# Three columns, two key tiles and the end of layer 1: four edits to a hybrid of attention and a two-way scan

**Profiler page.** One profiled execution on the slowest core, in us unless ns is written; L12 is line 12 of the kernel. 1 busy time (PEld: TensorE's weight loads), 2 busy tenths in 40 slices (PEclk: granted clock), 3 DMA queues, 4 the chain that ended last, 5 costly groups with the idle time before them and its releaser, 6 DMA issues.

```text
span 6761.2 us, 96884 instructions
## 1 busy us (share of the span) xinstructions
PE 6008.6 (89%) x31264; PEld 2684.7 (40%) x31264; DVE 4774.2 (71%) x10293; ACT 3865.5 (57%) x8102; POOL 3717.7 (55%) x2405
## 2 busy tenths in 40 slices
PE   6999988996699998899769999789967999979996
PEld 1222226663122222666412222266632222226663
DVE  6888827775788882777567888377747888827774
ACT  1777764444177776444417777644441777764444
POOL 0888863334088886333408888633340888853334
PEclk6999989997599998999759999999975999989997
DMA  2455440000145544000014554400001455530000
GB/s 53 100 110 109 106 91 0 0 0 2 49 105 109 108 106 87 0 0 0 1 51 103 111 109 106 87 0 0 0 18 40 103 110 111 106 78 0 0 0 13
DMA packets 76190, 386.23 MB, mean 57 GB/s; under 512 B 16232, under 2 KB 29424, under 8 KB 32880
## 3 DMA queue, kind: packets, MB, share of 16 engines
q0 software_dynamic: 46080, 335.56, 23.5%
q1 hardware_dynamic: 29808, 46.81, 2.5%
HBM read 12.96 MB, written 8.39 MB: 3 GB/s over the span
## 4 chain that ended last, share of the span: by engine, by line
PE 61%; DVE 9%; ACT 8%; POOL 8%; issue 6%; DMA 5%; SPq 1%; ACTq 0%; POOLq 0%; DVEq 0%
PE PS L496 10%; PE PS L523 9%; PE PS L473 9%; POOL AR L997 5%; DVE SM L1159 5%; PE PS L594 3%; PE PS L718 3%; PE PS L625 3%; PE PS L646 3%; PE PS L622 3%; DMA AR<-AR 3%; PE PS L590 2%; PE PS L627 2%; PE PS L630 2%; DMA XH<-AR 2%
## 5 line engine op out<-in xcount | busy, mean ns | idle before, releaser
L1159 DVE TENSOR_REDUCE SM<-PS 128x1 f32<-128x512 f32 x4096 | 2532.8, 681 | 528.5 <-PE PS L473 528.3
L799 ACT ACTIVATE AR<-PS,SM 128x512 f32<-128x512 f32 x4096 | 2484.8, 688 | 672.2 <-PE PS L523 570.5
L473 PE MATMUL PS<-KST,QST 96*128 96x512 f16 x3072 | 1300.4, 426 | 79.2 <-DMA QST<-QS 75.8
L997 POOL TENSOR_TENSOR AR<-AR 128x2048 f32<-128x2048 f32 x272 | 1274.3, 4685 | 19.4 <-POOL AR L997 0.5
L523 PE MATMUL PS<-QST,KST 98*128 98x512 f16 x3072 | 1142.0, 387 | 105.2 <-ACT AR L799 104.7
L496 PE MATMUL PS<-AR,XT 128*32 128x512 f32 x8192 | 1099.8, 609 | 14.2 <-ACT SM L784 14.2
L997 POOL TENSOR_TENSOR XH<-XH,AR 128x2048 f32<-128x2048 f32 x272 | 1055.8, 3882 | 68.1 <-ACT AR L799 48.5
L523 PEld LDWEIGHTS PS<-QST,KST 98*128 98x128 f16 x3072 | 288.7, 98 | 1123.2 <-ACT AR L799 918.7
L830 ACT ACTIVATE AR<-PS 128x262 f32<-128x262 f32 x256 | 99.5, 389 | 927.3 <-PE PS L594 927.3
L473 PEld LDWEIGHTS PS<-KST,QST 96*128 96x128 f16 x3072 | 304.7, 99 | 632.8 <-DVE SM L1159 375.4
L1025 POOL TENSOR_TENSOR AR<-AR,QS 128x256 f32<-128x256 f32 x256 | 224.8, 878 | 577.5 <-DVE AR L1286 577.5
(11 more groups left out here) (206 smaller groups left out, 9104.1 us busy)
## 6 DMA issues: line engine op xcount, KB each, us to landing
AR<-AR POOLq DMA_DIRECT2D x160, 1024.0 KB, 7.0
XH<-AR POOLq DMA_DIRECT2D x160, 1024.0 KB, 7.0
KST<-AR SPq DMA_DIRECT2D x48, 256.0 KB, 5.5
QST<-QS SPq DMA_DIRECT2D x288, 32.0 KB, 1.9
X<-x SPq DMA_DIRECT2D x16, 512.0 KB, 5.7
out<-X SPq DMA_DIRECT2D x4, 2048.0 KB, 6.3
SM<-QS SPq DMA_DIRECT2D x96, 32.0 KB, 1.9
QST<-convw_bc SPq DMA_DIRECT2D x8, 256.0 KB, 7.7
```

Of the source, the lines that this page charges most:

```text
L473: mm(PS[:, c % NM, :], QST[t % 3][0:QROWS, h, 128 * qs:128 * qs + 128], KST[0:QROWS, h, kg * 512:kg * 512 + 512], start=True, stop=True).t ...
L799: A(PR[:, (t * NK + kt) % SLOTS, h, :], PS[:, SCORES + (t * UNITS + u) % NS, :], ACT.Exp, scale=SC[:, 2:3]).then_inc(probs_ready, 1)
L997: g_.tensor_tensor(ACCP[t % 2], ACCP[t % 2], probs, ALU.add).then_inc(pool_added, 1)
L1159: v.tensor_reduce(MX[t % 2][:, h * 4 + qs, kg:kg + 1], PS[:, PLACE["max", t, n] % NM, :], AX.X, ALU.max).then_inc(wide_done, 1)
```

**Starting point.**

| what | value |
|---|---|
| time, median of 3 | 6754.93 us (6751.14 to 6769.71) |
| profiled execution: its own time, and its span | 6763.11 us, 6761.2 us |
| busy: PE, DVE, ACT, POOL | 89%, 71%, 57%, 55% of the span |
| attention, 200 to 900 us: granted clock; PE, DVE, ACT, POOL busy | 1.00; 680.4, 558.3, 543.8, 593.1 us |
| router, 1544 to 1590 us: granted clock; PE, DVE, ACT, POOL busy | 0.50; 21.3, 23.2, 18.7, 12.6 us |
| GpSimd's first DMA issue of three query tiles in a row (XH, AR, XH) | 484.27, 583.07, 683.30 us |
| first batch, router: RY's reciprocal ends, last logits' matmul ends | 1529.7, 1588.8 us |

**Reference program.**

```python
x = x + conv_attention(group_norm(x))            # softmax(q k^T / sqrt(32)) v, projected
t = tokens(x)
h_f = mamba(layer_norm(t), fwd); h_b = mamba(layer_norm(t)[reversed], bwd)[reversed]
t = t + h_f + h_b                                # each: (yg * rsqrt(mean(yg*yg) + eps) * norm_w) @ out_proj
n = layer_norm(t)
p = softmax(n @ router_w + router_b)             # top 2, rescaled to sum 1
t = t + sum_k top_p[k] * (n @ expert_w[k] + expert_b[k])
```

**Modification.**

- TensorE sums key tile 31 alone; 27 and 30 go to GpSimd, which has 21 key tiles (20 adds).
- AR is 16 columns longer, and its accumulators begin at column 12291 in place of 12288.
- Between the scan and the experts the scaling by RY and both residual sums are two scaled adds a chunk on VectorE, in place of 8 scalings a group on ScalarE and 2 adds a group on GpSimd. The normalisation goes from VectorE to ScalarE, with a bias of minus mean times rstd.
- All chunks' logits lie in PSUM bank 4 and are added to the router's bias at once.

```diff
-PE_TILES = [27, 30, 31]
+PE_TILES = [31]
...
-        AR = sb("AR", [128, 16384])
+        AR = sb("AR", [128, 16400])
...
-        SUMS = [AR[:, 12288:16384], XH[:, 3:T + 3]]
+        SUMS = [AR[:, 12291:16387], XH[:, 3:T + 3]]
...
@@ TensorE
-                    pe.wait_ge(e1_norm, (b * NG + j + 1) * (GROUP + 1))
+                    pe.wait_ge(tn_act, (b * NG + j + 1) * GROUP)
...
-                    if j >= 2:
-                        pe.wait_ge(e2_dve, b * NG + j - 1)
-                    for n in range(GROUP):
-                        i = mm(PS[:, 4 + j % 2, NE * n:NE * n + NE], XN[:, GROUP * j + n, :], Wr[:, :], start=True, stop=True)
+                    for c in range(GROUP * j, GROUP * j + GROUP):
+                        i = mm(PS[:, 4, NE * c:NE * c + NE], XN[:, c, :], Wr[:, :], start=True, stop=True)
...
@@ ScalarE
-                def scaled(j):
-
-                    for c in range(GROUP * j, GROUP * j + GROUP):
-                        for d in range(2):
-                            A(HO[:, d, c, :], HO[:, d, c, :], ACT.Copy, scale=RY[:, d, c:c + 1]).then_inc(ho_scaled, 1)
...
+                def normalised_tokens(j):
+
+                    act.wait_ge(e1_norm, (b * NG + j + 1) * 2)
+                    if j >= 2:
+                        act.wait_ge(e2_turned, b * NG + j - 1)
+                    for n in range(GROUP):
+                        c = GROUP * j + n
+                        A(TN[j % 2][:, n, :], XT[:, c, :], ACT.Identity, scale=S32[1][:, c:c + 1], bias=S32[2][:, c:c + 1]).then_inc(tn_act, 1)
...
                 for j in range(NG + 2):
-                    if j < NG:
-                        scaled(j)
-                    if 1 <= j <= NG:
-                        deviation(j - 1)
                     if j >= 2:
                         turned_copy(j - 2)
+                    if j < NG:
+                        deviation(j)
+                    if 1 <= j <= NG:
+                        normalised_tokens(j - 1)
...
@@ GpSimd
-                for j in range(NG):
-                    pool.wait_ge(ho_scaled, (b * NG + j + 1) * 2 * GROUP)
...
-                    g_.tensor_tensor(h0, h0, h1, ALU.add).then_inc(tokens_added, 1)
-                    pool.wait_ge(tokens_added, (b * NG + j) * 2 + 1)
...
-                    g_.tensor_tensor(xt, xt, h0, ALU.add).then_inc(tokens_added, 1)
...
@@ VectorE
-                    dve.wait_ge(tokens_added, (b * NG + j + 1) * 2)
-                    for c in range(GROUP * j, GROUP * j + GROUP):
+                    mine = (b * NG + j) * 4 * GROUP
+                    for d in range(2):
+                        for n in range(GROUP):
+                            c = GROUP * j + n
+                            if d == 1:
+                                dve.wait_ge(e1_stats, mine + n + 1)
+                            v.scalar_tensor_tensor(out=XT[:, c, :], in0=HO[:, d, c, :], scalar=RY[:, d, c:c + 1], in1=XT[:, c, :],
+                                                   op0=ALU.mult, op1=ALU.add).then_inc(e1_stats, 1)
+                    for n in range(GROUP):
+                        c = GROUP * j + n
+                        dve.wait_ge(e1_stats, mine + GROUP + n + 1)
                         v.bn_stats(STE[:, c, :], XT[:, c, :]).then_inc(e1_stats, 1)
...
-                    for n in range(GROUP):
-                        c = GROUP * j + n
-                        v.tensor_scalar(TN[j % 2][:, n, :], XT[:, c, :], MVE[:, c, 0:1], S32[1][:, c:c + 1],
-                                        ALU.subtract, ALU.mult).then_inc(e1_norm, 1)
...
-                    v.tensor_tensor(LG[0][:, GROUP * j:GROUP * j + GROUP, :], PS[:, 4 + j % 2, 0:NE * GROUP].rearrange("p (c e) -> p c e", e=NE),
-                                    Br[:, :].unsqueeze(1).to_broadcast([128, GROUP, NE]), ALU.add).then_inc(e2_dve, 1)
...
+                    v.scalar_tensor_tensor(out=S32[2][:, cols], in0=MVE[:, cols, 0], scalar=-1.0, in1=S32[1][:, cols],
+                                           op0=ALU.mult, op1=ALU.mult).then_inc(e1_norm, 1)
...
+                dve.wait_ge(e2_logits, (b + 1) * NG)
+                v.tensor_tensor(LG[0], PS[:, 4, 0:NE * NK].rearrange("p (c e) -> p c e", e=NE),
+                                Br[:, :].unsqueeze(1).to_broadcast([128, NK, NE]), ALU.add).then_inc(e2_dve, 1)
```

More of the change, by code:

```diff
@@ L303, in hybrid_kernel @@
         e_act = sem("e_act")
-        ho_scaled = sem("ho_scaled")
-        tokens_added = sem("tokens_added")
         e1_stats = sem("e1_stats")
@@ L308, in hybrid_kernel @@
         e1_norm = sem("e1_norm")
+        tn_act = sem("tn_act")
         e2_turned = sem("e2_turned")
@@ L893, in _ @@
                 A(RY.rearrange("p d c -> p (d c)"), SSQ.rearrange("p d c -> p (d c)"), ACT.Sqrt, bias=EPS[:, 0:1], scale=1.0 / DI).then_inc(e_act, 1)
-                act.wait_ge(e_dve, b * E_DVE + 1)
-                def scaled(j):
-                    for c in range(GROUP * j, GROUP * j + GROUP):
-                        for d in range(2):
-                            A(HO[:, d, c, :], HO[:, d, c, :], ACT.Copy, scale=RY[:, d, c:c + 1]).then_inc(ho_scaled, 1)
                 def deviation(j):
-                    act.wait_ge(e1_stats, (b * NG + j + 1) * 2 * GROUP)
+                    act.wait_ge(e1_stats, (b * NG + j + 1) * 4 * GROUP)
                     A(S32[1][:, GROUP * j:GROUP * j + GROUP], MVE[:, GROUP * j:GROUP * j + GROUP, 1], ACT.Sqrt, bias=EPS[:, 0:1]).then_inc(rstd_act, 1)
+                def normalised_tokens(j):
[5 more added lines that the diff above has]
+                        A(TN[j % 2][:, n, :], XT[:, c, :], ACT.Identity, scale=S32[1][:, c:c + 1], bias=S32[2][:, c:c + 1]).then_inc(tn_act, 1)
                 def turned_copy(j):
@@ L1068, in _ @@
                         half((b + 1) * NK - left, NK - 1 - left, d, left)
-                for j in range(NG):
-                    pool.wait_ge(ho_scaled, (b * NG + j + 1) * 2 * GROUP)
-                    group = lambda a: a.rearrange("p c n -> p (c n)")
-                    h0, h1 = [group(HO[:, d, GROUP * j:GROUP * j + GROUP, :]) for d in range(2)]
-                    g_.tensor_tensor(h0, h0, h1, ALU.add).then_inc(tokens_added, 1)
-                    pool.wait_ge(tokens_added, (b * NG + j) * 2 + 1)
-                    xt = group(XT[:, GROUP * j:GROUP * j + GROUP, :])
-                    g_.tensor_tensor(xt, xt, h0, ALU.add).then_inc(tokens_added, 1)
                 for c in range(NK):
@@ L1337, in statistics @@
                 def statistics(j):
-                    dve.wait_ge(tokens_added, (b * NG + j + 1) * 2)
-                    for c in range(GROUP * j, GROUP * j + GROUP):
+                    mine = (b * NG + j) * 4 * GROUP
[9 more added lines that the diff above has]
+                        dve.wait_ge(e1_stats, mine + GROUP + n + 1)
                         v.bn_stats(STE[:, c, :], XT[:, c, :]).then_inc(e1_stats, 1)
-                    wait_alone(dve, e1_stats, (b * NG + j) * 2 * GROUP + GROUP)
+                    wait_alone(dve, e1_stats, mine + 3 * GROUP)
                     for c in range(GROUP * j, GROUP * j + GROUP):
@@ L1350, in normalise @@
                     v.reciprocal(S32[1][:, cols], S32[1][:, cols]).then_inc(e1_norm, 1)
-                    dve.wait_ge(e1_norm, (b * NG + j) * (GROUP + 1) + 1)
-                    if j >= 2:
-                        dve.wait_ge(e2_turned, b * NG + j - 1)
-                    for n in range(GROUP):
-                        c = GROUP * j + n
-                        v.tensor_scalar(TN[j % 2][:, n, :], XT[:, c, :], MVE[:, c, 0:1], S32[1][:, c:c + 1],
-                                        ALU.subtract, ALU.mult).then_inc(e1_norm, 1)
-                def logits(j):
-                    dve.wait_ge(e2_logits, b * NG + j + 1)
-                    v.tensor_tensor(LG[0][:, GROUP * j:GROUP * j + GROUP, :], PS[:, 4 + j % 2, 0:NE * GROUP].rearrange("p (c e) -> p c e", e=NE),
-                                    Br[:, :].unsqueeze(1).to_broadcast([128, GROUP, NE]), ALU.add).then_inc(e2_dve, 1)
-                for j in range(NG + 2):
+                    dve.wait_ge(e1_norm, (b * NG + j) * 2 + 1)
+                    v.scalar_tensor_tensor(out=S32[2][:, cols], in0=MVE[:, cols, 0], scalar=-1.0, in1=S32[1][:, cols],
+                                           op0=ALU.mult, op1=ALU.mult).then_inc(e1_norm, 1)
+                for j in range(NG + 1):
                     if j < NG:
                         statistics(j)
-                    if 1 <= j <= NG:
+                    if j >= 1:
                         normalise(j - 1)
-                    if j >= 2:
-                        logits(j - 2)
-                dve.wait_ge(e2_dve, (b + 1) * NG)
+                dve.wait_ge(e2_logits, (b + 1) * NG)
+                v.tensor_tensor(LG[0], PS[:, 4, 0:NE * NK].rearrange("p (c e) -> p c e", e=NE),
+                                Br[:, :].unsqueeze(1).to_broadcast([128, NK, NE]), ALU.add).then_inc(e2_dve, 1)
+                dve.wait_ge(e2_dve, b + 1)
```

**After the run.** New time over old: 0.973, so faster.

| kernel | median | against the kernel before |
|---|---|---|
| before | 6753.03 us (6746.32 to 6769.71) | |
| changed | 6572.89 us (6568.25 to 6577.55) | 0.973, 95% interval 0.971 to 0.9749 |

The change takes 180 us off; 138 us (6755 to 6617) were predicted, with 6570 as the lower end. The profiled execution of the changed kernel has a span of 6566.4 us; the two profiled executions lie 194.8 us apart, some 15 us more than the medians, so shares read from the traces add up to 194.8.

A forecast was written before the change was run, and what follows sets the result against it. TensorE was taken to set the pace in most attention query tiles, and DVE alone the router after the change. 6755 - 78 + 6 - 72 = 6611 us, taken as 6617, range 6570 to 6665.

The forecast's parts named there:

- what the columns are worth: Attention, AR query tiles: equal offsets end, GpSimd's add falls from 4685 towards 3882 ns, gaining 1.4 us for each AR tile.
- Two key tiles off TensorE: Attention: two of three key tiles' sums leave TensorE for GpSimd, about 1.0 us each, 2 us a query tile.
- GpSimd has room for twenty adds: Attention, GpSimd: twenty adds of about 3.9 us and ten issues of 0.7 us are 86 us, inside 97 us.
- strongest way to a slower kernel: Attention and router: AR's adds stay at 4.7 us, DVE's longer list eats the groups' gain: 6853 us; chance of slower 0.03.
- The last query tile: End of each batch's attention: two more adds fill a wait for the DMA, costing about 1.5 us, 6 in four batches.
- The router: Between scan and experts: DVE alone sets about 4.3 us a group instead of 7.4, saving 18 us a batch, 72 in all.
- a normalisation slowed by GpSimd: Between scan and experts: 3.1 of a group's 7.4 us are a normalisation on DVE, slowed while GpSimd adds.
- The 6 us that the prediction took off its sum: Whole kernel: some of a freed wait usually returns, so 6617 us was taken in place of the summed 6611.

**Why the time fell by more than was predicted.**

**The outcome and its main cause.** The kernel went from 6753 to 6573 us. By the traces, 111.5 us came from the first seven query tiles of the four batches and 80 us from the router. The attention's share hangs on the three columns: alone they give 66.6 us of it, the two key tiles alone 9.4, both together 111.5; some 35 us need both. With the columns alone the kernel took 6694.9 us, ratio 0.9892; with all of the change but them 6666.4 us, ratio 0.9858 where the whole change has 0.973. GpSimd's 128 x 2048 add takes 4.5 to 4.87 us with the accumulator 0, 8 or 16 float32 columns off, where it starts at the same place within 32 bytes as the probabilities, and 3.80 to 4.12 us with it 3 columns off. At the slow rate GpSimd needs 10.03 us for three key tiles in a batch's first query tile, falls behind, and issues its accumulating DMAs late; their slots stay taken and ScalarE's exponentials wait for them, 75.6 us in all before, 5.8 us with the columns alone, 104.5 us with two more key tiles and no columns. In the router, all logits now lie in one PSUM bank and VectorE adds the bias to them once, behind its loop over the groups, which takes a wait of 2.7 us out of each turn; with the bias added group by group again, all of the router's gain was lost.

**The step that failed: what the columns are worth.** The prediction took 1.4 us for each AR tile, the difference of one AR tile (100.2 us) and one XH tile (98.8 us) from the middle of a batch, and so 5.6 us a batch. Measured with the columns alone, it is 16.6 us a batch (66.6 in four). The mechanism was right; the term was read from tiles that don't stand for all. A batch's first query tile has no denominators and no reciprocals of a tile before it, so its other work is quicker (96.5 us with the columns alone, 94.6 with the whole change) and GpSimd's slow pace held it at 105.7 us, 11.3 of them in ScalarE's waits for late DMAs, against 2.8 in the next AR tile; tile 6, also in AR, was held at 100.9 us and takes 97.0 with the columns alone. A look at the distances between all tiles' first DMAs would have shown 105.7 beside 100.2.

**Two key tiles off TensorE: right way, a little less.** The prediction had 2.0 us a query tile, from four key tiles that took 14.6 us where ordinary ones take 12.6. An XH tile went from 98.8 to 97.1 us: 1.7 us. From the columns alone to the whole change the seven tiles of four batches lose 44.9 us, where 56 were predicted. That GpSimd has room for twenty adds holds only with the columns: without them the two key tiles gave 9.4 us in these tiles, and 15.2 and 16.9 with the useless shifts of 16 and 8 columns. The prediction's strongest way to a slower kernel named just this, the adds in AR staying slow; it didn't come about since they fell to 3886 ns, and when they did stay slow in the run with the columns taken back, the kernel was still 1.4% faster than before, as the router's gain stayed.

**The last query tile.** Predicted: 1.5 us longer a batch, since two adds fill a wait for the DMA. From its first DMA to TensorE's first sum over the DMAs' accumulator it went from 86.7 to 89.2 us in the first batch, and by 7.6 us over the four, where 6 were predicted. Together with the layer norm and the scan behind it, nothing is left of it (2598.7 us before, 2597.5 after), but those stages differ by some 13 us from batch to batch within one trace, so that this can't be put down to the change.

**The router: nearly its size, with half of its reason missing.** The prediction said that VectorE would set the pace at 4.3 us a group and the router would be 18 us shorter a batch; it is 3.66 us and 20 us. It gave as the reason for the 7.4 us before that 3.1 of them were a normalisation slowed by GpSimd, and named no wait for the logits. The chain of waits of the kernel before shows one turn of the loop (start, time, engine, tile written, line):

```profile
1556.90 3.10 DVE AR L1356 x4
1560.01 0.04 issue
1560.05 1.11 PE PS L693 x4
1561.16 1.52 PE PS L702 x8
1562.68 0.02 issue
1562.71 0.19 DVE QS L1362
1562.90 0.79 DVE QS L1341 x4
```

VectorE normalises, TensorE transposes that group and then makes the last group's logits, and VectorE, in its program's order, can't begin the next statistics before it has added the bias to those logits: 2.7 us of idle time in each turn. That wait is what the single bank removes. With it put back alone, a group took 8.26 us and the kernel 6668.74 us, ratio 0.9861: nothing of the router's gain is left, although the scaled adds were on VectorE and the normalisation on ScalarE. The single bank alone, beside the old sums and normalisation, wasn't run; 7.4 less 2.7 leaves 4.7 us a group at best (an estimate), and it is 3.66.

The slowed normalisation was real. Four in a row took 3.10 us beside GpSimd's adds. In the view of its line, one took from 333 to 1428 ns, with a median of 341:

```profile
L1356 DVE TENSOR_SCALAR AR<-XT,QS x128: 333/341/1428, 1538.9 to 6650.0; 128x128 f32<-128x128 f32 x128
```

And the last groups, for which GpSimd has no more adds to do, show what it was worth. There four normalisations took 1.11 us and a turn of the loop, from one addition of the bias to the next, 5.42 us:

```profile
1577.52 0.19 DVE L1362 TENSOR_TENSOR QS<-PS,Br 128x32 f32<-128x32 f32 x1 [2.72 <-PE PS L702]
...
1579.11 1.11 DVE L1356 TENSOR_SCALAR AR<-XT,QS 128x128 f32<-128x128 f32 x4
...
1582.94 0.19 DVE L1362 TENSOR_TENSOR QS<-PS,Br 128x32 f32<-128x32 f32 x1 [2.71 <-PE PS L702]
```

So of the 7.4 us the slowing was 2.0 and the wait for the logits 2.7. In the Trainium skill, "SBUF — State Buffer", section "SBUF: two separate sides", VectorE, in a mode that uses two ports or with two inputs in SBUF, and GpSimd share a port pair that one of them holds for a whole instruction while the other stands still. The trace fits this: the longest normalisation, 1428 ns, is 1087 ns over the median, within one GpSimd add of that stage (1.26 us); that it ran in such a mode, no run here shows.

**The sum.** Term by term, predicted against the traces: seven tiles 78 and 111.5 us, of it the columns 22 and 66.6, the key tiles 56 and 44.9; the last tile a loss of 6 and of 7.6 (with the layer norm and the scan behind it, 1.2 us less than before); the router 72 and 80. The 6 us that the prediction took off its sum, because some of a freed wait usually returns, went the wrong way.

**What to carry to other kernels.**

When one engine may be setting the pace, measure every repetition of the stage, the first and the last above all: a lag that costs 1.4 us in the middle cost 8 to 11 at the start, where the other engines have less to do. When a float32 add on GpSimd is slower in one place than in another, look at where its two inputs start: in this kernel's adds they should not begin at the same place within 32 bytes, and three columns of padding cured it. In a pipelined loop over groups, a small operation that waits for a far stage, placed in the order of the engine that sets the pace, closes the loop over the whole chain; gather such operations behind the loop.

**What the runs showed of the hardware.**

- GpSimd's 128 x 2048 float32 add: 3886 ns on average with the accumulator 3 columns off, and 4667, 4666 and 4668 ns with it 0, 8 and 16 columns off, in the same program. The shortest are 3800 and 4494 ns. The Trainium skill, "GPSIMD Engine Reference", section "Elementwise — side-by-side cycle accounting", has 4497 ns for an add of 2048 float32; the trace agrees where the inputs start alike (4494 ns), and where they don't the measured 3800 ns decides.
- With the output 3 columns off and both inputs alike (the first add of each query tile) it takes 4521 ns on average: the inputs' places decide, not the output's.
- The XH accumulators, 3 columns from the start of another tensor, take the same time (3885 ns) as the ones 3 columns off in AR. Where that tensor starts within 32 bytes isn't known, so only one unequal place was tried for sure.
- An accumulating DMA waits in GpSimd's order behind its adds, so 0.8 us more an add (4685 and 3882 ns) became 75.6 us of waiting on ScalarE, an engine that was itself busy only 57% of the span.
